# First and rest sums in one 64-column table with a single gather, and the first half of the first live states normed ahead of all columns

## The edit

Rest sums and first sums are written side by side into one buffer of 64 columns, which lies in `wide_c`; it is stored as one table `both_sums` and gathered once, 12 columns. Of the 45 live state scatters, 12 now stand ahead of the gathers of the second sums, 12 between those and the gathers of the third sums, and 21 behind. In the first live batch VectorE and ScalarE norm the first half (22 columns), then all 196 columns, then the second half (23 columns).

```diff
-        rest_sums, first_sums = (dram(n, (P * NARROW, D)) for n in ("rest_sums", "first_sums"))
+        both_sums = dram("both_sums", (P * NARROW, 2 * D))
...
+        second_both = second_words[:, SECOND:3 * SECOND].rearrange("p (t d) -> p t d", d=2 * D)
+        second_e, second_s1 = second_both[:, :, 0:D], second_both[:, :, D:2 * D]
+        live_both = wide_c[:, :, :].rearrange("p t d -> p (t d)")[:, 0:2 * LIVE].rearrange("p (t d) -> p t d", d=2 * D)
+        rest_s, first_s = live_both[:, :, 0:D], live_both[:, :, D:2 * D]
...
-                turns = ((rest_sums, live_s), (first_sums, live_s), (second_sums, second_s), (third_sums, second_s))
+                turns = ((both_sums, live_both), (second_sums, second_s), (third_sums, second_s))
                 for turn, (table, of) in enumerate(turns):
                     for n, half in enumerate(halves(of.shape[1])):
-                        sp.wait_ge(sums_made, 2 * turn + n + 1)
+                        sp.wait_ge(sums_made, 2 * turn + n + 3)
                         sp.dma_start(by_slot(table)[:, half], of[:, half]).then_inc(sums_stored, 16)
...
+            def dense_between(parts):
+                norm(parts[0:1])
+                norm(slots_norm(x_state, buf_a, buf_c))
+                norm(parts[1:2])
...
                 at_second(second_x, x2_table, LAST_AT, got_second_x)
-                gp.wait_ge(sums_stored, 16 * 4)
-                at_second(second_s1, first_sums, RANK_AT, got_first_sums)
-                at_second(second_e, rest_sums, RANK_AT, got_rest_sums)
+                gp.wait_ge(sums_stored, 16 * 2)
+                at_second(second_both, both_sums, RANK_AT, got_first_sums)
                 gp.wait_ge(got_level3, 16 * LEVEL2)
                 gp.wait_ge(h_made, 4)
+                put_states(range(LEVEL2))
+                gp.wait_ge(sums_stored, 16 * 4)
+                at_third(second_sums, got_second_sums)
+                put_states(range(LEVEL2, 2 * LEVEL2))
                 gp.wait_ge(sums_stored, 16 * 6)
-                at_third(second_sums, got_second_sums)
-                put_states(range(LEVEL2))
-                gp.wait_ge(sums_stored, 16 * 8)
                 at_third(third_sums, got_third_sums)
-                put_states(range(LEVEL2, NARROW))
+                put_states(range(2 * LEVEL2, NARROW))
...
                 v.wait_ge(state_kept, 1)
                 v.wait_ge(state_stored, 16 * len(X1_PARTS))
+                first_half, second_half = halves(NARROW)
+                v.wait_ge(got_live[0], 16 * (first_half.stop - first_half.start))
+                layer_norm(NARROW_NORM[0:1])
+                v.sem_inc(h_made, 1)
                 layer_norm(slots_norm(x_state, buf_a, buf_c, mean_ps, inv_ps))
                 v.sem_inc(input_ready, 1)
-                as_live_arrive(got_live, 1, norm_live)
+                v.wait_ge(got_live[1], 16 * (second_half.stop - second_half.start))
+                layer_norm(NARROW_NORM[1:2])
+                v.sem_inc(h_made, 1)
...
                 for n, half in enumerate(halves(NARROW)):
-                    weigh(live_rest)(n, half)
-                live_sums()
+                    weigh(live_rest, rest_s)(n, half)
+                live_sums(rest_s)
...
-                v.wait_ge(sums_stored, 16 * 2)
                 as_live_arrive(got_live, 2, norm_then_weigh)
-                live_sums()
+                live_sums(first_s)
                 v.wait_ge(got_first_sums, 16 * LEVEL2)
                 second_sums_of(second_s1)
-                v.wait_ge(got_rest_sums, 16 * LEVEL2)
                 v.wait_ge(got_second_sums, 16 * LEVEL2)
                 link(v.tensor_tensor(second_e, second_e, second_g, ALU.add))
-                v.wait_ge(sums_stored, 16 * 6)
+                v.wait_ge(sums_stored, 16 * 4)
                 second_sums_of(second_e)
```

More of the change, by code:

```diff
@@ L140, in gnn @@
         rows_left = rows[:, :, :].rearrange("p t r -> p (t r)")[:, TILES * D:]
-        live_s, live_rest = (in_live(rows_left, n) for n in range(2))
+        live_rest = in_live(rows_left, 1)
         live_rest_words = rows_left[:, LIVE:]
@@ L219, in gnn @@
         SECOND = LEVEL2 * D
-        second_x, second_s1, second_e = (live_g.rearrange("p t d -> p (t d)")[:, n * SECOND:(n + 1) * SECOND].rearrange(
-            "p (t d) -> p t d", d=D) for n in range(3))
+        second_words = live_g.rearrange("p t d -> p (t d)")
+        second_x = second_words[:, 0:SECOND].rearrange("p (t d) -> p t d", d=D)
+        second_both = second_words[:, SECOND:3 * SECOND].rearrange("p (t d) -> p t d", d=2 * D)
+        second_e, second_s1 = second_both[:, :, 0:D], second_both[:, :, D:2 * D]
+        live_both = wide_c[:, :, :].rearrange("p t d -> p (t d)")[:, 0:2 * LIVE].rearrange("p (t d) -> p t d", d=2 * D)
+        rest_s, first_s = live_both[:, :, 0:D], live_both[:, :, D:2 * D]
         second_g, second_s, second_h = (live_rest.rearrange("p t d -> p (t d)")[:, n * SECOND:(n + 1) * SECOND].rearrange(
@@ L460, in gnn @@
         got_first_sums = sem("got_first_sums")
-        got_rest_sums = sem("got_rest_sums")
         got_second_sums = sem("got_second_sums")
@@ L886, in _, with dense_first, second_layer @@
             act.wait_ge(count_known, 1)
-            def second_layer(parts):
+            def dense_first(parts):
+                norm(slots_norm(x_state, buf_a, buf_c))
+                norm_halves(parts)
+            def dense_between(parts):
+                norm(parts[0:1])
+                norm(slots_norm(x_state, buf_a, buf_c))
+                norm(parts[1:2])
+            def second_layer(parts, first_norms):
                 act.wait_ge(state_spread, 1)
                 act.activation(x_state, buf_b, ACT.Copy).then_inc(state_kept, 1)
-                norm(slots_norm(x_state, buf_a, buf_c))
-                norm_halves(parts)
+                first_norms(parts)
                 pair_sources()
@@ L896, in narrow @@
             def narrow():
-                second_layer(NARROW_NORM)
+                second_layer(NARROW_NORM, dense_between)
                 act.wait_ge(level2_put, 16 * LISTED2)
@@ L935, in wide @@
             def wide():
-                second_layer(WIDE_NORM)
+                second_layer(WIDE_NORM, dense_first)
                 norm_halves(WIDE_NORM)
@@ L2115, in narrow, with weigh @@
                 live_weight = live_in.bitcast(FP32)[:, 1:1 + NARROW, WEIGHT_AT]
-                def weigh(of):
+                def weigh(of, to):
                     def one(n, half):
-                        link(v.tensor_tensor(live_s[:, half], of[:, half], bcast(live_weight[:, half], D), ALU.mult))
+                        link(v.tensor_tensor(to[:, half], of[:, half], bcast(live_weight[:, half], D), ALU.mult))
                     return one
@@ L2123, in norm_then_weigh, with live_sums @@
                     norm_live(n, half)
-                    weigh(live_h)(n, half)
-                def live_sums():
-                    group_prefix(live_s, NARROW, live_sums=live_q, then=lambda half: v.sem_inc(sums_made, 1))
+                    weigh(live_h, first_s)(n, half)
+                def live_sums(of):
+                    group_prefix(of, NARROW, live_sums=live_q, then=lambda half: v.sem_inc(sums_made, 1))
                 def second_sums_of(buf):
@@ L2622, in narrow @@
                 pair_layers()
-                group_carry(live_s, NARROW - 1)
+                group_carry(rest_s, NARROW - 1)
                 turn_wide(wide_row[:, :])
-                group_carry(live_s, NARROW - 1)
+                group_carry(first_s, NARROW - 1)
                 for _ in range(2):
```

## What the kernel has to compute

```python
h = jnp.maximum(_layernorm(x, axis=-1), 0.0)
x = x + _L0_gnn_ref(h, edge_attr_16, edge_index_t, L0_gnn_kernel, L0_gnn_bias)
h = jnp.maximum(_layernorm(x, axis=-1), 0.0)
x = x + _L1_gnn_ref(h, ..., edge_index)        # two linear layers with batch norm per edge, summed by src
h = jnp.maximum(_layernorm(x, axis=-1), 0.0)
x = x + _L2_gnn_ref(h, edge_weight, src, dst, 3)
h = jnp.maximum(_layernorm(x, axis=-1), 0.0)
x = x + _L3_gnn_ref(h, edge_index, ...)        # softmax-weighted sums, then a two-layer MLP
return x

def _L2_gnn_ref(emb, edge_weight, row, col, num_layers):
    w = edge_weight[:, None]
    X = emb
    for _ in range(num_layers):
        msgs = w * X[col]
        X = jax.ops.segment_sum(msgs, row, num_segments=n)
    return X
```

## Where the time went without the edit

| what | us |
|---|---|
| time before, median of 3 runs | 1667.33 |
| lowest and highest run | 1658.71, 1667.34 |
| the profiled execution's own time | 1658.55 |
| its span | 1656.8 |
| GpSimd busy | 1215.7 (73% of the span) |
| VectorE busy | 1126.5 (68%) |
| TensorE matmul busy | 595.6 (36%) |
| ScalarE busy | 180.7 (11%) |

### Its profile

The page is one execution under the profiler, slowest core; times in us unless marked ns, Lnnn a source line. Parts: engine busy times, 40 slices in busy tenths (PEclk is TensorE's granted clock), DMA queues, the critical chain, the costliest instruction groups (busy, mean ns, idle before and its releaser), DMA issues.

```text
span 1656.8 us, 12192 instructions
## 1 busy us (share of the span) xinstructions
PE 595.6 (36%) x2523; PEld 318.2 (19%) x2523; DVE 1126.5 (68%) x3242; ACT 180.7 (11%) x374; POOL 1215.7 (73%) x1193
## 2 busy tenths in 40 slices
PE   0106774126666453373500225500000004655550
PEld 0002221012222243121300113200000003434440
DVE  7779998349999999898838874761312069788600
ACT  0000000000000131000102322500000002222210
POOL 5777776777777777777767577787777744777775
PEclk9999887555555555555555567755555555555555
DMA  1314772511111111120122022020000031000000
GB/s 39 88 44 162 249 249 69 185 20 20 19 20 19 14 14 14 21 85 1 13 87 88 10 91 90 9 102 12 24 13 14 12 106 29 23 23 23 11 13 9
DMA packets 53800, 88.38 MB, mean 53 GB/s; under 512 B 25216, under 2 KB 44712, under 8 KB 49753
## 3 DMA queue, kind: packets, MB, share of 16 engines
q0 software_dynamic: 37712, 19.20, 7.8%
q1 hardware_dynamic: 9550, 42.33, 6.7%
q10 hardware_dynamic: 6458, 26.03, 4.3%
HBM read 43.22 MB, written 45.23 MB: 53 GB/s over the span
## 4 chain that ended last, share of the span: by engine, by line
POOL 45%; DVE 28%; issue 18%; PE 4%; DMA 2%; POOLq 1%; ACT 1%; DVEq 0%; SPq 0%
POOL buf_ab L973 12%; POOL x_src L973 9%; POOL rows L973 7%; POOL out_x L979 6%; POOL h_table L979 5%; DVE x_ring L1624 5%; DVE wide_c L1629 5%; POOL key_b L973 3%; DVE buf_ab L1690 2%; POOL level_table L979 2%; DVE buf_ab L1683 2%; DVE x_src L2009 2%; PE ps_o L2482 1%; PE ps_o L2480 1%; POOL key_i L973 1%
## 5 line engine op out<-in xcount | busy, mean ns | idle before, releaser
L979 POOL DMA_INDIRECT out_x<-rows,tail_index x196 | 199.5, 1018 | 98.3 <-issue 59.0
L973 POOL DMA_INDIRECT buf_ab<-in_x,dst_raw x196 | 199.4, 1018 | 69.6 <-issue 69.6
L973 POOL DMA_INDIRECT rows<-edge_rows,row_index x196 | 200.1, 1021 | 64.7 <-issue 59.4
L973 POOL DMA_INDIRECT x_src<-in_x,src_index x196 | 202.3, 1032 | 59.7 <-issue 59.7
L2412 PE MATMUL ps_u<-bond_rows,w_t 32*128 32x512 f32 x392 | 150.5, 1132 | 107.4 <-DVE x_ring L1624 98.9
L1624 DVE TENSOR_TENSOR x_ring<-ps_u,rows 128x1024 f32<-128x1024 f32 x98 | 115.3, 1218 | 5.7 <-PE ps_u L2412 2.0
L973 POOL DMA_INDIRECT x_src<-x_table,key_i x90 | 94.1, 1046 | 33.0 <-issue 27.1
L979 POOL DMA_INDIRECT h_table<-x_src,hot x90 | 89.6, 995 | 36.4 <-issue 27.1
L1629 DVE TENSOR_REDUCE wide_c<-x_ring 128x64 f32<-128x1024 f32 x98 | 114.3, 1207 | 0.0
L2503 PE MATMUL ps_o<-hot 128*128 128x391 f16 x392 | 100.4, 387 | 33.3 <-DVE hot L1339 31.6
L1337 DVE TENSOR_SCALAR hot<-lo_iota,src_lo 128x782 f16<-128x782 f16 x196 | 87.5, 446 | 3.3 <-PE ps_t L2498 1.4
(11 more groups left out here) (482 smaller groups left out, 1712.4 us busy)
## 6 DMA issues: line engine op xcount, KB each, us to landing
x_ring<-in_x ACTq DMA_DIRECT2D x6, 1136.0 KB, 5.6
out_x<-x_ring ACTq DMA_DIRECT2D x6, 1136.0 KB, 4.6
y_table<-x_ring SPq DMA_DIRECT2D x8, 784.0 KB, 8.6
buf_ab<-h_table SPq DMA_DIRECT2D x4, 1568.0 KB, 8.4
buf_ab<-in_x ACTq DMA_DIRECT2D x5, 1136.0 KB, 5.4
out_x<-buf_ab ACTq DMA_DIRECT2D x5, 1136.0 KB, 4.2
edge_rows<-buf_ab SPq DMA_DIRECT2D x7, 700.0 KB, 3.4
buf_ab<-in_x,dst_raw POOLq DMA_INDIRECT x196, 3.4
```

What stands on the lines that cost most here:

```text
L973: gp.indirect_dma_start(out=to, out_offset=None, in_=table, in_offset=bass.IndirectOffsetOnAxis(ap=rows_at, axis=0), bounds_check=table.sh ...
L979: gp.indirect_dma_start(out=table, in_=of, in_offset=None, out_offset=bass.IndirectOffsetOnAxis(ap=rows_at, axis=0), bounds_check=table.sh ...
```

## A guess before measuring

GpSimd's indirect DMAs at 1.30 us each were taken to set the time where the change acts. 9 us (wait) + 15.6 us (12 gathers) = 24.6 us off 1667.3 or 1658.7 gave 1642.7 or 1634; predicted 1641 us, range 1631 to 1649.

## On the chip

The edit saved 1.5% of the run time.

The changed kernel takes 1637.33 us in the median of 4 runs (1633.11 to 1642.92), against 1663.02 us for the kernel before in 4 runs (1657.92 to 1667.34). The ratio is 0.9848, 95% interval 0.9819 to 0.9878: 25 us less. The profiled execution took 1641.03 us, its span is 1639.3 us, 17.5 us shorter than the span before.

What follows compares the result with a forecast made beforehand.

Steps and rivals of the forecast that it cites:

- The wait ahead of the first scatter: At the first state-table scatter: GpSimd's 9.26 us wait for VectorE goes once the first live half is normed first, 9 us gained.
- The 12 gathers fewer: On GpSimd from 1209.69 us: the merged table takes off 12 gathers at 1.30, 15.6 us, all reaching the end.
- The moved scatters give VectorE its time: In place of the dropped gathers: 12 scatters give VectorE the time for the second sums that those gathers gave.
- VectorE's slack ahead of the batch-normed layer: VectorE idled 24.38 us there; its work comes 7 us later and must be done 9 us earlier, leaving 8 us.
- Which wait stood closest: Strongest way to a slower kernel: all columns' norm, 13 us later, sets the batch-normed layer, 1680 us; slower by over 0.5%: 0.02.
- The median: For the whole kernel: 1667.3 gives 1642.7 us, the shorter runs' 1658.7 gives 1634; 1641 was taken.

## Afterwards

### Why the prediction was right, and where it was off

The forecast was 1641 us in a range of 1631 to 1649, from a gain of 24.6 us; measured were 1637.33 us and a ratio of 0.9848, 25 us. The main cause is that GpSimd's queue of indirect DMAs (gathers and scatters of one column each), 1.30 us apiece, sets the time between the second layer and the fourth, and the change takes out of it one wait of 9.3 us and 12 gathers of 15.6 us, while the waits that this could have opened stay closed. From the first gather of live states to the first scatter of second-level states the kernel before took 446.68 us and the changed one 421.57.

**The wait ahead of the first scatter.** The forecast put 9 us on norming the first live half ahead of all columns. The wait fell from 9.26 to 0.30 us. The norm order alone, with both tables kept, made that stretch 9.87 us shorter and the kernel 8 us faster (ratio 0.9951, 0.9925 to 0.9977). Right.

**The 12 gathers fewer.** The forecast was 15.6 us, all of it at the end. The merged table alone, with the old norm order, made the stretch 16.02 us shorter (ratio 0.9902, 0.9867 to 0.9936). The wait and the gathers, each taken out alone, add to 25.89 us, against 25.11 for both together. Right.

**The moved scatters give VectorE its time.** The forecast held that 12 scatters in place of the dropped gathers cover the making of the second sums. With the merged table but the scatters left in their old places, GpSimd waited 10.95 us for the store of the second sums and the stretch was 10.12 us longer. Right, and it shows that the merged table needs the moved scatters for most of its gain: with the scatters in their old places the stretch was 14.99 us shorter than before, 9.87 of which the norm order gives by itself, so about 5 us are left for the table.

**VectorE's slack ahead of the batch-normed layer.** Slack is the time that VectorE sits idle there before its first operation of that layer. The forecast reckoned that the norm of the first live half can start 3 us after the 22nd gather is issued, that VectorE's work comes 7 us later, and that 8 us of slack are left. This step was off. VectorE started 6.42 us after that issue, its work came 10.3 us later (its lists ended 126.9 us after the first gather instead of 116.5), and 5.53 us were left. The 3.4 us by which the start is late are a load: two copies of 1568 KB each from the state table are issued at 904.62 us, while the last gathers of the half are still to come. With that load issued only after the half was normed, VectorE started 2.52 us after the issue and had 9.27 us of slack. It changed nothing in the total, as the slack lies on no chain.

**Which wait stood closest.** The forecast named the batch-normed layer as the place where a later norm of all columns would first be felt. It looked at one of two consumers only. When both live halves were normed ahead of all columns, VectorE's work came some 20 us later, and the wait that opened first was another: GpSimd stopped 19.44 us for the table of the rest edges' running sums, and the kernel took 1652.03 us in its one run. In the changed kernel that table's store is issued 12.3 us ahead of the gathers from it, in that experiment, with a load beside it, 10.7 us ahead; the traffic of the changed kernel's store ends 3 us ahead of them. So only some 1.6 to 3 us separate the changed kernel from that wait. The consumer that the forecast did name was hardly farther off: the batch-normed layer's table landed 2 us ahead of the first gather from it, on top of VectorE's 5.53 us of slack, and in the experiment, by an estimate, GpSimd would have waited some 16 us for it had it not waited already. The sum held in part by luck: the wait for the running sums stayed closed, and the forecast had not looked at it.

**The median.** The forecast took 24.6 us off two levels of the kernel before, 1667.3 and 1658.7, and set 1641 between 1643 and 1634. The runs of the changed kernel lie at 1633 and at 1641 to 1643, so the levels were carried over whole. That the median lies 3.7 us under the forecast is due to how many of the four runs fell on each level, which nothing in the forecast could tell.

### What to carry to other kernels

Where one engine issues a queue of equal small DMAs at a fixed pace, as here at 1.30 us, count the DMAs and the waits of that queue: taking n of them out is worth n times the pace only if something else stands in their place where a slower engine needs the time, so move independent ones up into the gap. When work is put ahead of a long step on another engine, follow every consumer of that step, not the one with the largest visible idle time: a wait that shows nothing before can be the first to open. And look at which large transfers start just when a small one is waited for.

### What the runs showed of the hardware

**A gather held until VectorE's operation ends.** The runs of the kernel before, and those of the changed kernel, lie on two levels some 8 us apart. In the seven profiles of this study the spread comes before the changed stretch: the first gather of live states begins at 868.75 to 870.47 us in four of them and at 876.66, 877.63 and 879.35 us in three, and in those three one gather of `key_b` takes 8.45, 8.46 and 11.25 us instead of 1.0. From the timeline of the kernel after:

```profile
766.31 14.83 DVE L1569 TENSOR_TENSOR_SCAN wide_c<-goes_on,wide_c 128x196 f32<-128x196 f32 x32
...
773.54 8.46 POOL L984 DMA_INDIRECT key_b<-node_last,hot  x1 [0.30 <-issue]
782.30 0.99 POOL L984 DMA_INDIRECT key_b<-node_last,hot  x1 [0.30 <-issue]
```

The gather ends at 782.00, 0.86 us after the train of 32 scans at 781.14. In the kernel before, the same train starts at 766.30 and the gathers beneath it take 1.06 to 1.25 us; none is held. So the changed stretch begins 7.2 us later in the profile after than in the profile before, which is why the spans differ by 17.5 us only, and the stretches by 25. Such holds show in other places in every run; from the timeline of the kernel before:

```profile
1081.58 6.16 DVE L1890 TENSOR_TENSOR rows<-rows,wide_c 128x5760 f32<-128x5760 f32 x1
1081.71 6.88 POOL L979 DMA_INDIRECT level_table<-key_t,edge_id  x1 [0.30 <-issue]
```

This scatter ends at 1088.59, 0.85 us after VectorE's addition at 1087.74. Just ahead of it runs a train of 32 scans of which one input lies in PSUM (`ps_o`), and every scatter that starts beneath it takes 0.98 us:

```profile
1066.61 14.71 DVE L1558 TENSOR_TENSOR_SCAN wide_c<-ps_o,wide_c 128x196 f32<-128x196 f32 x32
...
1072.71 0.98 POOL L979 DMA_INDIRECT level_table<-key_t,edge_id  x1 [0.30 <-issue]
```

The addition here and the train of scans above have both inputs in SBUF. The Trainium skill's page "SBUF — State Buffer" (Who interferes with whom) says that VectorE and GpSimd take a shared port pair as an exclusive lock and that GpSimd's descriptors wait for it; it counts copies, casts and tensor-scalar operations among VectorE's takers of both ports, and says that a tensor-tensor operation with both inputs in SBUF contends with GpSimd's reads but did not stall DMAs in its probe. Here an indirect DMA does wait behind an addition of two SBUF tiles and behind a train of scans, to 0.85 us after their end, so the measurement decides. Why one DMA is held and its neighbours under the same scans are not stays open. That VectorE's operation is what holds it is read from these times alone: no run moved one to see.

**A large load holds up the landing of small gathers.** Behind the two loads of 1568 KB the 22nd gather was waited for 6.42 us from its issue, and 2.52 us with the loads moved away. In the kernel after, the stretches of the window view (busy time of each engine, granted clock, share of the DMA engines, GB/s) give the load:

```profile
904.60:915.00 10.40, 0.00 (x0) 0.00 (x0) 0.00 (x0) 0.00 (x0) 7.98 (x8) 0.50 0.86 321
```

The DMA engines are 86% busy at 321 GB/s from the issue of the load until VectorE starts. VectorE needs nothing of that load for the half it norms; the gathers that it does need share the DMA engines with it.
